# Attention with expert routing: the rank product moved four units later, sinks written once, inverse denominators widened by the reciprocal and turned by two transposes

## The diff under test

The choice is made and marked in one step, `9 + 4q`, and the rank product with its count and the picking of slots run in step `14 + 4q` (before: marked and counted in step `10 + 4q`); buffers `hot` and `chosen` are doubled, and the rows are sent four steps later. Three conversions go: indices are compared as integers, the marks are summed straight into bf16, and slots straight into int32. The sink values stand in their own last column of `prob`, written once for each of the four buffers before the loop; the masked scores lie one column to the right, and the exponential writes them one column to the left. The reciprocal writes each of a unit's four inverse denominators 64 times (128x4 becomes 128x256), and two transposes put them into PSUM in place of four products with the identity.

```diff
+    def marks(st):
+        q, k = divmod(st - 9, 4)
+        return q if k == 0 and 0 <= q < ROWS * TB else None
+    def counts(st):
+        q, k = divmod(st - 14, 4)
+        return q if k == 0 and 0 <= q < ROWS * TB else None
...
                         if counted is not None:
-                            pe.wait_ge(s["chosen_bf_ready"], counted + 1)
-                            pe.matmul(m.ps[:, PT_A, 0:E], m.before_bf[:], m.chosen_bf[:], start=True, stop=True)
-                            pe.matmul(m.ps[:, PT_A, E:2 * E], m.ones_bf[:], m.chosen_bf[:], start=True, stop=True).then_inc(s["rank_done"], 1)
+                            pe.wait_ge(s["chosen_ready"], counted + 1)
+                            pe.matmul(m.ps[:, PT_A, 0:E], m.before_bf[:], m.chosen[:, counted % 2, :], start=True, stop=True)
+                            pe.matmul(m.ps[:, PT_A, E:2 * E], m.ones_bf[:], m.chosen[:, counted % 2, :], start=True, stop=True).then_inc(s["rank_done"], 1)
...
                         for j in range(2):
-                            for half in range(2):
-                                n = 2 * half + j
-                                mm = pe.matmul(m.ps[DH * half:DH * half + DH, YP, (2 + j) * P:(3 + j) * P],
-                                               bc(m.rden[:, u % 2, n:n + 1], [P, DH]), m.ident[:], start=True, stop=True)
+                            mm = pe.transpose(m.ps[:, YP, (2 + j) * P:(3 + j) * P], m.rden[:, u % 2, j, :, :].rearrange("p h r -> p (h r)"), m.ident[:])
                         mm.then_inc(s["PV_done"], 1)
...
-                        nc.vector.tensor_copy(m.prob[:, u % 4, :, W:W + 1], m.nsink[:, g * HG:(g + 1) * HG, None]).then_inc(s["sinks_set"], 1)
                         for j in range(HG):
-                            nc.vector.tensor_tensor_reduce(out=m.prob[:, u % 4, j, w0:W], in0=S[u % 2][:, j, w0:W],
+                            nc.vector.tensor_tensor_reduce(out=m.prob[:, u % 4, j, 1 + w0:1 + W], in0=S[u % 2][:, j, w0:W],
...
-                        nc.vector.reciprocal(m.rden[:, u % 2, :], m.rowsum[:, u % 3, :]).then_inc(s["rinv_ready"], 1)
+                        nc.vector.reciprocal(m.rden[:, u % 2, :, :, :], bc(m.rowsum[:, u % 3, :].rearrange("p (h j) -> p j h", j=2)[:, :, :, None], [P, 2, 2, DH])).then_inc(s["rinv_ready"], 1)
+                    for g in range(KV):
+                        nc.vector.tensor_copy(m.prob[:, g, :, W + 1:W + 2], m.nsink[:, g * HG:(g + 1) * HG, None]).then_inc(s["sinks_set"], 1)
...
-                        nc.vector.tensor_copy(m.idxf[:, q, :], m.idx8[:, 0:TOPK]).then_inc(s["idxf_ready"], 1)
-                        nc.vector.tensor_tensor(m.hot[:], bc(m.idxf[:, q, :, None], [P, TOPK, E]), bc(m.iota_e[:, None, :], [P, TOPK, E]),
+                        nc.vector.tensor_tensor(m.hot[:, q % 2, :, :], bc(m.idx8[:, q, 0:TOPK, None], [P, TOPK, E]), bc(m.iota_e[:, None, :], [P, TOPK, E]),
                                                 ALU.is_equal).then_inc(s["hot_ready"], 1)
-                        nc.vector.tensor_reduce(m.chosen[:], m.hot[:].rearrange("p k e -> p e k"), AXX, ALU.add).then_inc(s["chosen_ready"], 1)
-                        nc.vector.tensor_copy(m.chosen_bf[:], m.chosen[:]).then_inc(s["chosen_bf_ready"], 1)
+                            nc.vector.tensor_reduce(m.chosen[:, q % 2, :], m.hot[:, q % 2, :, :].rearrange("p k e -> p e k"), AXX, ALU.add).then_inc(s["chosen_ready"], 1)
...
-                        nc.vector.tensor_reduce(m.slotf[:], m.picked[:], AXX, ALU.add).then_inc(s["slotf_ready"], 1)
-                        nc.vector.tensor_copy(m.slot[:, q, :], m.slotf[:]).then_inc(s["slot_ready"], 1)
+                            nc.vector.tensor_reduce(m.slot[:, q, :], m.picked[:], AXX, ALU.add).then_inc(s["slot_ready"], 1)
...
-                            nc.scalar.activation(m.prob[:, u % 4, j, w0:W + 1], m.prob[:, u % 4, j, w0:W + 1], ACT.Exp,
+                            nc.scalar.activation(m.prob[:, u % 4, j, w0:W + 1], m.prob[:, u % 4, j, 1 + w0:W + 2], ACT.Exp,
...
-                        sent, choice = divmod(st - 11, 4)
+                        sent, choice = divmod(st - 15, 4)
```

More of the change, by code:

```diff
@@ L543, in attention @@
              "proj_done x2_ready x2_sq ms_ready r3_ready x2T_done x2Ts_ready gate_done gate_ready kept "
-             "top_ready idx_ready idxf_ready hot_ready chosen_ready chosen_bf_ready rank_done slots_ready carry_ready picked_ready slotf_ready slot_ready biased_0 biased_1")
+             "top_ready idx_ready hot_ready chosen_ready rank_done slots_ready carry_ready picked_ready slot_ready biased_0 biased_1")
     PT_A, PT_B, YP, PREP_BANK = 4, 5, 6, 7
@@ L565, in attention @@
     END = U + 12
-    def chooses(st):
+    def marks(st):
         q, k = divmod(st - 9, 4)
-        return (q if k == 0 and 0 <= q < ROWS * TB else None), (q if k == 1 and 0 <= q < ROWS * TB else None)
+        return q if k == 0 and 0 <= q < ROWS * TB else None
+    def counts(st):
+        q, k = divmod(st - 14, 4)
+        return q if k == 0 and 0 <= q < ROWS * TB else None
     if True:
@@ L604, in small_read @@
                             pe.wait_ge(s["gate_ready"], q + 1)
-                        if chooses(st)[1] is not None:
-                            pe.wait_ge(s["carry_ready"], chooses(st)[1] + 1)
+                        if counts(st) is not None:
+                            pe.wait_ge(s["carry_ready"], counts(st) + 1)
                     def transposes(u):
@@ L624, in small_products @@
                         q, k = small(st)
-                        counted = chooses(st)[1]
+                        counted = counts(st)
+                        if st >= U:
+                            small_read(st - 1)
                         if k in (0, 2, 3) or counted is not None:
                             pe.wait_ge(s["PTs_a"], min(st + 1, U))
-                            if st >= U:
-                                small_read(st - 1)
                         if counted is not None:
-                            pe.wait_ge(s["chosen_bf_ready"], counted + 1)
-                            pe.matmul(m.ps[:, PT_A, 0:E], m.before_bf[:], m.chosen_bf[:], start=True, stop=True)
-                            pe.matmul(m.ps[:, PT_A, E:2 * E], m.ones_bf[:], m.chosen_bf[:], start=True, stop=True).then_inc(s["rank_done"], 1)
+                            pe.wait_ge(s["chosen_ready"], counted + 1)
+                            pe.matmul(m.ps[:, PT_A, 0:E], m.before_bf[:], m.chosen[:, counted % 2, :], start=True, stop=True)
+                            pe.matmul(m.ps[:, PT_A, E:2 * E], m.ones_bf[:], m.chosen[:, counted % 2, :], start=True, stop=True).then_inc(s["rank_done"], 1)
                         if k == 0:
@@ L704, in _, with find @@
                     mask(0)
                     mask(1)
-                    def choose(q):
-                        logit = m.logit[:, q % 2, :]
+                    def find(q):
                         dve.wait_ge(s["gate_ready"], q + 1)
-                        nc.vector.max(m.top8[:, q, :], logit).then_inc(s["top_ready"], 1)
+                        nc.vector.max(m.top8[:, q, :], m.logit[:, q % 2, :]).then_inc(s["top_ready"], 1)
                         dve.wait_ge(s["top_ready"], q + 1)
-                        if q >= 1:
-                            dve.wait_ge(s["idxf_ready"], q)
-                        nc.vector.max_index(m.idx8[:], m.top8[:, q, :], logit).then_inc(s["idx_ready"], 1)
+                        nc.vector.max_index(m.idx8[:, q, :], m.top8[:, q, :], m.logit[:, q % 2, :]).then_inc(s["idx_ready"], 1)
@@ L714, in choose, with mark @@
+                    def mark(q):
                         dve.wait_ge(s["idx_ready"], q + 1)
-                        nc.vector.tensor_copy(m.idxf[:, q, :], m.idx8[:, 0:TOPK]).then_inc(s["idxf_ready"], 1)
-                        dve.wait_ge(s["idxf_ready"], q + 1)
-                        if q >= 1:
-                            dve.wait_ge(s["picked_ready"], q)
-                        nc.vector.tensor_tensor(m.hot[:], bc(m.idxf[:, q, :, None], [P, TOPK, E]), bc(m.iota_e[:, None, :], [P, TOPK, E]),
+                        if q >= 2:
+                            dve.wait_ge(s["picked_ready"], q - 1)
+                        nc.vector.tensor_tensor(m.hot[:, q % 2, :, :], bc(m.idx8[:, q, 0:TOPK, None], [P, TOPK, E]), bc(m.iota_e[:, None, :], [P, TOPK, E]),
@@ L720, in choose @@
                                                 ALU.is_equal).then_inc(s["hot_ready"], 1)
-                    def mark(q):
                         dve.wait_ge(s["hot_ready"], q + 1)
-                        nc.vector.tensor_reduce(m.chosen[:], m.hot[:].rearrange("p k e -> p e k"), AXX, ALU.add).then_inc(s["chosen_ready"], 1)
-                        dve.wait_ge(s["chosen_ready"], q + 1)
-                        if q >= 1:
-                            dve.wait_ge(s["rank_done"], q)
-                        nc.vector.tensor_copy(m.chosen_bf[:], m.chosen[:]).then_inc(s["chosen_bf_ready"], 1)
```

(38 more changed lines are left out.)

## What the kernel has to compute

```python
q, k, v = ...                                   # 16 heads, 4 key heads, 64 wide, rotary
logits = jnp.einsum('bhqd,bhkd->bhqk', q, k) / math.sqrt(DH)
logits = jnp.where((j > i) | (i - j > WINDOW), -jnp.inf, logits)
lse = jax.nn.logsumexp(logits, axis=-1, keepdims=True)
denom_log = jnp.logaddexp(lse, attn_sink.reshape(1, H, 1, 1))
y = jnp.einsum('bhqk,bhkd->bhqd', jnp.exp(logits - denom_log), v)
x = x + (y @ proj_w + proj_b)
glogits = _rmsnorm(x, ffn_norm_w) @ gate_w + gate_b
topv, topi = jax.lax.top_k(glogits, TOPK)       # 4 of 32 experts for each token
```

## Where the time went without the edit

| | |
|---|---|
| median of 3 runs | 1344.74 us (1340.12 to 1345.44) |
| profiled execution | 1347.94 us, span 1346.2 us |
| busy in the whole span: PE, DVE, ACT, POOL | 1047.8, 846.1, 610.4, 491.2 us |
| busy from 200 to 792 us (592 us of attention): PE, DVE, ACT, POOL | 508.88, 437.59, 358.49, 275.19 us |
| granted TensorE clock there | 0.94 |

### Its profile

One profiled execution on the slowest core, in us unless ns is written; L12 is line 12 of the kernel. 1 busy time (PEld: TensorE's weight loads), 2 busy tenths in 40 slices (PEclk: granted clock), 3 DMA queues, 4 the chain that ended last, 5 costly groups with the idle time before them and its releaser, 6 DMA issues. The chain is left out here.

```text
span 1346.2 us, 37341 instructions
## 1 busy us (share of the span) xinstructions
PE 1047.8 (78%) x13570; PEld 758.0 (56%) x13570; DVE 846.1 (63%) x2913; ACT 610.4 (45%) x1964; POOL 491.2 (36%) x479
## 2 busy tenths in 40 slices
PE   4769887979888879798898832999987867667752
PEld 3536655656566556466566621888864544545442
DVE  5567777677787776767777732777644444345543
ACT  3447665655666656556666611333333312123200
POOL 1246256265354562653542230000017777700000
PEclk9779999999999999989899975999988777678765
DMA  9721011011011110110110007444422222200000
GB/s 254 233 83 59 17 54 58 20 59 48 33 58 33 50 61 19 60 47 34 50 40 18 18 24 227 126 134 133 135 72 51 52 58 58 54 11 11 10 12 18
DMA packets 101556, 87.22 MB, mean 65 GB/s; under 512 B 14848, under 2 KB 83072, under 8 KB 101376
## 3 DMA queue, kind: packets, MB, share of 16 engines
q1 hardware_dynamic: 76704, 56.72, 13.6%
q0 software_dynamic: 8192, 16.79, 4.3%
q10 hardware_dynamic: 16480, 11.32, 3.1%
HBM read 34.45 MB, written 29.36 MB: 47 GB/s over the span
## 5 line engine op out<-in xcount | busy, mean ns | idle before, releaser
L803 ACT ACTIVATE prob<-prob,negmx 128x257 f32<-128x257 f32 (+1 forms) x512 | 242.7, 477 | 52.9 <-DVE negmx L694 51.7
L887 POOL DMA_INDIRECT slots_x<-h,slot x128 | 127.1, 993 | 211.9 <-DVE slot L748 189.5
L694 DVE CUSTOM_DVE_ANT_0 prob<-ps,window,nsink 128x256 f32<-128x256 f32 (+1 forms) x512 | 199.1, 451 | 0.0
L403 POOL TENSOR_TENSOR swapped<-swapped,rope_sin 128x512 f32<-128x512 f32 x80 | 103.2, 1291 | 159.3 <-DMA swapped<-raw 158.8
L593 PE MATMUL ps<-qk 64*128 64x256 f32 (+1 forms) x1024 | 145.4, 407 | 6.2 <-PEq L88 5.8
L1384 POOL DMA_INDIRECT weu<-slots_y,slot_y x64 | 66.4, 1038 | 218.8 <-POOLq L88 199.6
L658 PE MATMUL ps<-probT,v 128*64 128x256 f32 x896 | 136.7, 423 | 2.1 <-DVE yT L785 1.9
L619 PE MATMUL ps<-ident,prob 128*128 128x128 f32 x896 | 129.7, 286 | 1.0 <-DVE carry L737 0.5
L619 PEld LDWEIGHTS ps<-ident,prob 128*128 128x128 f32 x896 | 98.6, 144 | 39.9 <-issue 28.6
L785 DVE TENSOR_TENSOR yT<-ps,yT 128x256 f32<-128x256 f32 x128 | 54.1, 423 | 104.8 <-ACT yT L855 102.6
L593 PEld LDWEIGHTS ps<-qk 64*128 64x128 f32 x1024 | 91.6, 206 | 34.9 <-issue 18.7
(11 more groups left out here) (219 smaller groups left out, 2004.0 us busy)
## 6 DMA issues: line engine op xcount, KB each, us to landing
swapped<-raw SPq DMA_DIRECT2D x160, 128.0 KB, 2.1
xblk<-slots_x SPq DMA_DIRECT2D x160, 64.0 KB, 2.0
slots_y<-yblk SPq DMA_DIRECT2D x40, 256.0 KB, 2.2
weu<-in_W_up ACTq DMA_DIRECT2D x2, 2048.0 KB, 15.6
acc<-in_x SPq DMA_DIRECT2D x4, 512.0 KB, 10.5
slots_x<-zero SPq DMA_DIRECT2D x4, 512.0 KB, 6.4
xT_kept<-xT SPq DMA_DIRECT2D x4, 512.0 KB, 4.3
x_biased<-xb SPq DMA_DIRECT2D x4, 512.0 KB, 5.6
```

The costliest lines, as they stand in the source:

```text
L403: nc.gpsimd.tensor_tensor(m.swapped[:, r % RING, :], m.swapped[:, r % RING, :], m.rope_sin[:], ALU.mult).then_inc(s["sin_ready"], 1)
L694: nc.vector.tensor_tensor_reduce(out=m.prob[:, u % 4, j, w0:W], in0=S[u % 2][:, j, w0:W], in1=m.window[:, w0:W], scale=-(float(DH) ** -0.5 ...
L803: nc.scalar.activation(m.prob[:, u % 4, j, w0:W + 1], m.prob[:, u % 4, j, w0:W + 1], ACT.Exp, bias=m.negmx[:, u % 2, j:j + 1], scale=-1.0, ...
L887: pool.indirect_dma_start(a["slots_x"][:, :], slots, m.h2[:, sent, :], None).then_inc(m.rows_sent, 16)
```

## Expected

VectorE was to become the limit: 4.1 + 1.67 - 0.29 - 0.29 = 5.2 us a unit, 5.6 with gaps and waits; +0.1 us over 128 units gives +13 us, so 1358 us, in 8 of 10 cases 1290 to 1405.

## Measured

New time over old: 1.0159, so slower.

The changed kernel takes 1363.97 us (median of 4 runs, 1361.08 to 1366.82) against 1342.43 us for the kernel before (4 runs): ratio 1.0159, 95% interval 1.0123 to 1.0195. It is slower by 1.6%. The profiled execution has a span of 1360.7 us against 1346.2.

The account below looks back on a forecast made before the run.

Parts of the forecast that it names:

- The sign: Whole kernel: slower by over 0.5% at chance 0.57, within 0.5% at 0.15, faster by over 0.5% at 0.28.
- the forecast of +13 us: Attention loop: each unit grows by 0.1 us, which over 128 units gives +13 us.
- 0.4 us of the second: Attention unit: semaphore gaps and the remaining wait behind the projection lift VectorE's demand of 5.2 us to 5.6 us.
- TensorE's wait for the marks goes, 84 us: Attention loop: marking the choice four units ahead removes TensorE's wait for the rank product's operand, 84.1 us over 31 times.
- A gain of up to 130 us by TensorE alone: Attention loop: by TensorE alone, without the wait and with cheaper denominators, the 128 units lose up to 130 us.
- The reciprocal's cost from two sizes: VectorE's reciprocal: 167 ns at 4 elements and 353 at 32 give 6.6 ns each, about 1.84 us at 256.
- VectorE's demand of 5.2 us and a unit of 5.6: Attention unit: VectorE needs 4.1 + 1.67 - 0.29 - 0.29 = 5.2 us; with gaps and waits 5.6, before 5.5.
- The units without preparation lose the most: Attention loop: units without preparation, now the shortest, lose the most from VectorE's new limit; no separate size given.
- The way to the other side: Reciprocal: 256 elements cost about 0.4 us, the loop gains about 95 us, to 1250; chance of over 0.5% faster 0.28.
- The two transposes cost TensorE 0.29 us a unit: Denominators on TensorE: two transposes at 95.3/660 us each cost 0.29 us against 0.67, so 0.38 us go per unit.

## Review

### Why the prediction was right

The prediction said 1358 us and slower, because a 256-element reciprocal would make VectorE the limit of the attention loop and its 128 units; 1364 us were measured, where the kernel before took 1342. The main cause is as it said: each reciprocal takes 1743 ns in place of 167, 128 times, 202 us more of VectorE. With the short reciprocal and the four products put back and all the rest of the change kept, the kernel took 1249 us, 7.2% less than before. With the reciprocal short and its four values copied to the same width, it took 1263 us. Put alone into the kernel before, the wide reciprocal with its transposes cost 9.7%, to 1477 us. Within the change it costs about as much: 1.0159/0.9279 = 1.095.

How the 1.58 us of added reciprocal become 0.88 us of added unit (4.62 us with the short reciprocal and the four products, 5.50 with the wide one and the transposes, all else of the change kept): with the short one VectorE is idle in 119 of 500 us, 1.10 us of each unit; with the wide one 0.43 us of idle time are left. So 0.67 us of the addition went into idle time, and by this sum 1.58 - 0.67 = 0.91 us lengthened the unit.

The sign came from the mechanism. That the size came out within 6 us is in part luck: the forecast of +13 us is a difference of 0.1 us between two units of 5.5 and 5.6 us, and 0.4 us of the second were put in by judgement for gaps and waits (0.43 were measured).

Point by point:

- *TensorE's wait for the marks goes, 84 us.* Right. Moving the rank product alone brought 4.8% (1282 us), leaving out the sink copies and conversions alone 3.2% (1303 us), both 7.2%.
- *A gain of up to 130 us by TensorE alone.* With the short reciprocal and the four products put back, and the rest of the change kept, 100 us came. The prediction left out that the wait costs a second time: before the change, TensorE stood for 3.44 us before a rank product, and the values after it took 1.98 us, which took 1.08 before it; the granted clock from 571 to 575 us was 0.57, near the lower of its two levels, 1.2 GHz. VectorE then waited 2.76 us for them. (First TensorE's timeline of the kernel before, then its window.)

```profile
563.29 1.08 PE L658 MATMUL ps<-probT,v 128*64 128x256 f32 x8
...
571.21 0.18 PE L632 MATMUL ps<-chosen_bf,before_bf 128*128 128x32 bf16 x1 [3.44 <-DVE chosen_bf L728]
571.23 0.18 PE L633 MATMUL ps<-chosen_bf,ones_bf 128*128 128x32 bf16 x1
571.35 1.98 PE L658 MATMUL ps<-probT,v 128*64 128x256 f32 x8
```

```profile
571.00:575.00 4.00, 3.79 (x24) 2.60 (x26) 0.82 (x5) 0.78 (x4) 1.26 (x1) 0.57 0.00 0
```

  This is the rule there and no single case: of the first 26 rank products before the change, 19 came after a wait of 3.2 to 4.9 us, and the granted clock over the four us from each was 0.50 to 0.68; seven came after 1.14 us, and it was 1.00. The mean clock from 200 to 700 us was 0.93 before, 0.99 with the rank product moved or the short reciprocal in the changed kernel, and 1.00 with the short reciprocal and a copy. By that, some 12% of the loop's 692 us (128 units of 5.41) were no longer at half speed, which is worth up to 41 us: an estimate, as the share of that time in which TensorE worked isn't measured.
- *The reciprocal's cost from two sizes.* The step that carried the forecast: 353 - 167 ns over 28 elements gave 6.6 ns an element and 1.84 us; measured 1.74 us, or (1743 - 353)/224 = 6.2 ns an element. The Trainium skill, page "VectorE: DVE Perf Modes", section "First, the fixed hardware budget", says that the reciprocal is an iterated divide "with a repeat count of 8". At the 0.96 GHz that its section "Specifications" gives, eight cycles for each of 256 elements would be about 2.1 us, an estimate from the page. The trace is below that and decides: 6.2 ns an element. What the engine does within an element no run shows.
- *VectorE's demand of 5.2 us and a unit of 5.6.* Measured 5.06 and 5.50. Of the terms, the reciprocal added 1.58 us (1.67 forecast), and what left VectorE with the sink copies and conversions was 4.00 + 1.58 - 5.06 = 0.52 (0.58 forecast). The unit before was 5.41 us, where the prediction took 5.5 from 93 reciprocals in 512 us; both ends were high by the same 0.1, so the difference, +0.09 a unit or 11 us, came out right. That the two errors cancelled is luck: either one alone is worth 13 us.
- *The units without preparation lose the most.* Right, and more than that: they alone lose. From the start of one reciprocal to the next, the 43 without went from 4.26 to 4.99 us on average, 32 us in all; the 84 with preparation went from 6.00 to 5.75, a gain of 20 us. The small loss is the difference of the two.
- *The way to the other side: a 256-element reciprocal of about 0.4 us, and 1250 us.* Its condition was false, 1.74 us. Its result was right for a cheap reciprocal: with the short one and four products the kernel took 1249 us.
- *The two transposes cost TensorE 0.29 us a unit.* Mis-sized: 0.45 us, because the figure was taken from a run of eight that overlap. It made no difference: with four products in their place the changed kernel took 1363.7 us.
- *Not foreseen:* the rows of the last tile leave four steps later. From the last reciprocal to the last row sent it was 801.3 - 781.1 = 20.2 us before and 814.4 - 790.6 = 23.8 us after. Those 3.6 us and the loop's 11, less the 1.8 by which the loop began earlier, are 13 of the 14.5 us between the profiled executions; the rest isn't located. The medians are 21.5 us apart because the profiled execution before, 1347.94 us, lies 5.5 above its median, and that of the changed kernel, 1362.50 us, 1.5 below.

### What to carry to other kernels

When work goes from a busy engine to an idle one, price the instruction at its new size on the new engine, from two sizes in the trace where there are two: the reciprocal was ten times dearer, though it was one instruction as before. Where a value is to be widened, compute it narrow and widen it with something cheap, or leave the widening to the product that already does it. Look at the kinds of units apart: a mean over the loop hid a gain in one kind and a loss in the other. And a wait of the busiest engine in the middle of its program costs more than its length, through the clock after it and through the engine that next waits for it in turn: with 43 us less of waiting this loop became 63.5 us shorter.

### What the runs showed of the hardware

Small copies and conversions on VectorE were slow beside GpSimd. In the kernel before, a 128x4 conversion takes 0.76 us here and ends as GpSimd's operation does (VectorE and GpSimd, timeline):

```profile
656.97 1.26 POOL L403 TENSOR_TENSOR swapped<-swapped,rope_sin 128x512 f32<-128x512 f32 x1 [1.64 <-DMA swapped<-raw]
...
657.49 0.76 DVE L715 CAST idxf<-idx 128x4 f32<-128x4 uint32 x1
```

657.49 + 0.76 and 656.97 + 1.26 are within 0.02 us. The 128x4 sink copy ran from 131 to 1930 ns over its 128 times. Of the 75 sink copies and conversions that took over 0.3 us there (48 copies, 15 and 12 of the two 128x4 conversions), 72 end within 0.1 us of the end of a GpSimd operation. With the conversion left out, the one-hot comparison, which reads two SBUF operands and comes next, took its place: 637 ns on average in the changed kernel against 414 before, and 709 ns against 425 where only the sink copies and conversions were left out. The 128x256 reciprocal was never slowed, 1734 to 1751 ns over 128 times, 75 of them while a GpSimd operation ran. The Trainium skill, page "SBUF — State Buffer", section "Who interferes with whom", says that copies and casts in a 2-port mode, and operations with two SBUF inputs, contend with GpSimd through the shared pair, while `tensor_reduce` never does. The trace agrees for all three, the reduction of the marks staying at 344 to 373 ns in the kernel before; in which mode the copies ran no run shows.
